# Scores ahead of the output projection, mask ahead of the residual, in the loop of a windowed attention

### Which function is being tuned?

```python
x = x + _L0_xattn_ref(_layernorm(x), ctx, ctx, ...)
x = x + _L0_ffn_ref(_layernorm(x), ...)
x = x + _L1_xattn_ref(_layernorm(x), ctx, ctx, wq, wk, wv, wo)
x = x + _L1_ffn_ref(_layernorm(x), Wr, br, W1, b1, W2, b2)

def _L1_xattn_ref(q, k, v, wq, wk, wv, wo):
    ...                                   # project, heads, rotary
    scores = jnp.einsum('bhqd,bhkd->bhqk', qh, kh) * DH ** (-0.5)
    scores = jnp.where((j <= i) & (j >= i - W), scores, -1e+30)
    probs = jax.nn.softmax(scores, axis=-1)
    out = jnp.einsum('bhqk,bhkd->bhqd', probs, vh)
    return out.transpose(0, 2, 1, 3).reshape(b, l, H * DH) @ wo.T

def _L1_ffn_ref(x, Wr, br, W1, b1, W2, b2):
    expert_idx = jnp.argmax(x @ Wr.T + br, axis=-1)
    ...                                   # the chosen expert's two layers
```

### Which lines change?

In the TensorE's loop the projection of tile t - 1 goes behind the scores of tile t + 3. In the VectorE's loop mask and maximum of tile t + 3 go ahead of the residual of tile t - 1. No instruction is added or taken away, and the waits inside the functions stay as they are.

```diff
@@ VectorE
             for t in range(NT):
                 if t + 1 < NT:
                     normalise(t + 1)
+                if t + 3 < NT:
+                    mask_and_max(t + 3)
                 if t >= 1:
                     residual(t - 1)
-                if t + 3 < NT:
-                    mask_and_max(t + 3)
                 if t >= 1:
                     row_norm(t - 1)
@@ TensorE
             for t in range(NT):
                 turn_probabilities(t)
-                if t >= 1:
-                    project_out(t - 1)
                 if t >= 2:
                     turn_row_norm(t - 2)
                 if t + 3 < NT:
                     scores(t + 3)
+                if t >= 1:
+                    project_out(t - 1)
                 if t == NT - 2:
```

### What did one profiled run look like?

One profiled execution on the slowest core, in us unless ns is written; L12 is line 12 of the kernel. 1 busy time (PEld: TensorE's weight loads), 2 busy tenths in 40 slices (PEclk: granted clock), 3 DMA queues, 4 the chain that ended last, 5 costly groups with the idle time before them and its releaser, 6 DMA issues.

```text
span 229.1 us, 6964 instructions
## 1 busy us (share of the span) xinstructions
PE 176.6 (77%) x2847; PEld 121.9 (53%) x2847; DVE 155.2 (68%) x357; ACT 86.9 (38%) x145; POOL 95.9 (42%) x85
## 2 busy tenths in 40 slices
PE   0489785679999859867974989997988205999990
PEld 0453252223555532423634879886786104899990
DVE  1729999861665539299999998999754450566760
ACT  0865902115343213500024534553542021677740
POOL 6720063244422443089984334344005820055554
PEclk9999997557999997999996799999999755799999
DMA  6999999205779787720000000007921214340000
GB/s 223 395 425 422 419 414 421 109 0 186 229 273 351 317 297 291 286 121 0 9 3 0 6 3 6 3 3 232 429 83 48 94 47 121 112 140 28 20 21 7
DMA packets 7648, 37.77 MB, mean 165 GB/s; under 512 B 1325, under 2 KB 3759, under 8 KB 5053
## 3 DMA queue, kind: packets, MB, share of 16 engines
q1 hardware_dynamic: 6753, 35.75, 40.8%
q0 software_dynamic: 864, 1.58, 2.1%
HBM read 35.74 MB, written 10.59 MB: 202 GB/s over the span
## 4 chain that ended last, share of the span: by engine, by line
PE 51%; DVE 19%; issue 9%; POOL 8%; ACT 6%; DMA 4%; SPq 1%; POOLq 1%; ACTq 0%; DVEq 0%
PE ps L1093 7%; PE ps L1101 6%; PE ps L1033 4%; PE ps L802 4%; PE ps L891 4%; PE ps L969 4%; PE ps L1001 3%; PE ps L909 3%; PE ps L794 3%; POOL r L315 2%; PE ps L901 2%; POOL r L316 2%; DVE r L551 2%; DMA cols<-in_cols 2%; DVE r L550 2%
## 5 line engine op out<-in xcount | busy, mean ns | idle before, releaser
L315 POOL TENSOR_TENSOR r<-r 128x512 f32<-128x512 f32 x13 | 16.6, 1275 | 47.8 <-DVE r L551 47.6
L370 POOL DMA_INDIRECT out<-r,token x15 | 14.8, 984 | 26.7 <-DVE token L762 25.2
L338 POOL TENSOR_TENSOR r<-r,small 128x1024 f32<-128x1024 f32 x8 | 15.3, 1917 | 12.1 <-DVE small L658 12.1
L550 DVE TENSOR_TENSOR r<-ps,con 128x1024 f32<-128x1024 f32 x13 | 15.8, 1218 | 4.8 <-PE ps L802 4.1
L1093 PE MATMUL ps<-r 128*128 128x128 f32 x120 | 18.1, 301 | 1.0 <-ACT r L489 1.0
L767 DVE TENSOR_TENSOR r<-ps,r 128x512 f32<-128x512 f32 x15 | 10.4, 692 | 12.3 <-PE ps L1093 7.0
L455 ACT ACTIVATE r<-r 128x1024 f32<-128x1024 f32 x8 | 8.5, 1059 | 26.5 <-POOL r L338 26.5
L802 PE MATMUL ps<-xnT,wq 128*128 128x512 f32 x32 | 15.5, 613 | 3.0 <-DVE r L551 2.4
L802 PE MATMUL ps<-cxT,wk 128*128 128x512 f32 x32 | 17.6, 682 | 0.0
L1093 PEld LDWEIGHTS ps<-r 128*128 128x128 f32 x120 | 16.6, 216 | 1.6 <-ACT r L489 1.6
L1033 PE MATMUL ps<-wo,xnT 128*128 128x128 f32 x128 | 16.3, 281 | 0.9 <-ACT xnT L483 0.8
(11 more groups left out here) (174 smaller groups left out, 358.8 us busy)
## 6 DMA issues: line engine op xcount, KB each, us to landing
r<-in_w SPq DMA_DIRECT2D x16, 1024.0 KB, 12.3
sorted_x<-in_blank SPq DMA_DIRECT2D x1, 8352.5 KB
r<-in_fw SPq DMA_DIRECT2D x2, 2048.0 KB, 11.0
r<-sorted_x SPq DMA_DIRECT2D x15, 128.5 KB, 2.1
x<-in_x SPq DMA_DIRECT2D x1, 512.0 KB, 3.9
cxT<-in_ctxT SPq DMA_DIRECT2D x1, 512.0 KB, 4.7
wk<-in_wk SPq DMA_DIRECT2D x1, 512.0 KB, 6.4
wv<-in_wv SPq DMA_DIRECT2D x1, 512.0 KB, 7.1
```

The source lines that it names most:

```text
L315: nc.gpsimd.tensor_tensor(dst(n, 2 * c), rc[r][:, 0], rs[r][:, 1], ALU.subtract)
L338: nc.gpsimd.tensor_tensor(sm[:, t % 3], sm[:, t % 3], each(mx1[:, t % 3], S), ALU.subtract).then_inc(s1_shifted, 1)
L370: nc.gpsimd.indirect_dma_start(a["out"], bass.IndirectOffsetOnAxis(token[:, b:b + 1], 0), ysb[:, b], None, bounds_check=T - 1, oob_is_err= ...
L550: nc.vector.tensor_tensor(rc[r].rearrange("p o (b s) -> p (o b) s", s=S), src, over(cos, 16), ALU.mult)
```

### What were the times without the change?

| | before |
|---|---|
| time, median of 3 runs | 229.25 us (227.7 to 229.32) |
| the profiled execution's own time | 231.0 us |
| its span | 229.1 us |
| PE busy over the span | 176.6 us (77%) |
| DVE busy | 155.2 us (68%) |
| ACT busy | 86.9 us (38%) |
| POOL busy | 95.9 us (42%) |
| granted TensorE clock, mean | 0.901 |

### What was predicted before the run?

The prediction took the VectorE as the bound in the changed passes and added about 0.65 us of waiting in each of four, 229.25 + 2.6 = 231.85 us; it predicted 231.8 us, 8 in 10 between 230.0 and 233.4 us.

### What happened to the run time?

The kernel now needs 5.9% more time.

| | before | after |
|---|---|---|
| time, median of 4 runs | 228.5 us (227.5 to 229.3) | 242.7 us (240.0 to 243.7) |
| ratio, 95% interval | | 1.059 (1.047 to 1.070) |
| profiled execution, span | 231.0 us, 229.1 us | 240.0 us, 238.2 us |
| VectorE busy | 155.2 us | 162.1 us |
| TensorE busy | 176.6 us | 176.5 us |

The prediction was 231.8 us (230.0 to 233.4). The direction came as forecast, the size did not: the loss is 13 to 14 us and not 2.6. The profiled execution is the fastest of the four after the change; the one of the kernel before took 2.5 us more than its median.

What follows compares the result with a forecast made beforehand.

Steps and rivals of the forecast that it cites:

- wait for GpSimd's power: Ahead of the VectorE's row norm in four passes: it stands still about 0.65 us each, 2.6 us in all.
- VectorE's waits for the TensorE: In the changed passes: only waiting for scores was forecast, about the same 0.8 us as before.
- The VectorE bounds these passes: Where the change acts: VectorE busy 6.76 us of a 7.00 us pass, TensorE 6.35 us.
- The row norm itself stays at 0.34 us: VectorE's row norm: the forecast gave its own duration no extra time, only the wait ahead of it.
- The waits for the scores stay about the same: VectorE's mask: 0.8 us of waiting may shrink, but scores start after a later attention product, so about the same.
- The attention product starts about 2.5 us later: TensorE, pass t: it must follow the residual's read of bank 0, now behind mask and maximum; the TensorE waits.
- the first part: The claim that the TensorE's attention product starts about 2.5 us later.
- The second part: The claim that the later attention product alone need not lengthen a pass, since the VectorE is the bound.
- The delay reaches the end in full: After the loop: routing and scatter hang on the VectorE, so the 2.6 us should reach the end.

### Why was the prediction right in direction and wrong in size?

The main cause of the measured loss is the VectorE's row norm, an instruction of 0.34 us, which after the change starts 0.07 us behind GpSimd's subtraction and is held until that ends: 1.92 us in each of four passes, 4 x 1.58 = 6.3 us in the trace, about half of the loss. Making GpSimd's subtraction wait for the row norm brought the changed kernel from 242.0 to 236.8 us. Delaying the row norm by about 0.4 us in the kernel before, with the loop's order kept, made that kernel slower by a ratio of 1.029 (1.012 to 1.046), and its row norm took 1.78 us. The rest is the wait for GpSimd's power, which was forecast, and longer waits for the TensorE, whose cause is only in part known.

The Trainium skill, "SBUF — State Buffer", section "Who interferes with whom", says that VectorE and GpSimd share a pair of ports of SBUF, the on-chip memory of the tiles, that an instruction like `tensor_scalar` can take it, and that "Whoever issues first gets the shared pair for the whole instruction; the other **fully blocks** (not throttle)." The trace agrees: ahead of the subtraction the row norm took 0.34 us, behind its start 1.92 us, ending with it. In the other direction the trace shows little: a subtraction that started 0.16 us behind the row norm took 1.94 us instead of 1.90. The section also says that `tensor_reduce` on this chip never contends; the reduction of the normalisation (L662) took 1.21 us with a subtraction running beside it, and 1.21 us without.

The sum of the four changed passes, from the end of one normalisation to a residual four passes on, 38.5 us against 27.4, 11.2 us more:

| term | predicted | measured |
|---|---|---|
| wait for GpSimd's power ahead of the row norm | 2.6 | 2.7 (0.67 + 0.68 + 0.66 + 0.67) |
| row norm held by the subtraction | none | 6.3 |
| VectorE's waits for the TensorE | as before | 2.4 more (0.47 + 0.55 + 1.35 + 1.12 against 0.48 + 0.36 + 0.22) |
| last step of the normalisation, no longer held | none | 0.7 less (1.39 to 1.23, four times) |
| sum | 2.6 | 10.7 of 11.2 |

- The VectorE bounds these passes: right for the last two of the four, at 8.7 us each, where it waited only for the power. In the first two it also waited 3.5 us for the TensorE. The table adds up its busy time and its waits, which says where the longer passes spend their time and not by itself why.
- The row norm loses the mask and maximum that covered GpSimd's power, and waits about 0.65 us a pass for it: right, 0.67 us.
- The row norm itself stays at 0.34 us: wrong, and this is the step that failed. The prediction moved the instruction and kept its price. It asked what the row norm waits for and not what starts beside it: GpSimd's queue has the power and then the subtraction, so an instruction that waits for the power begins together with the subtraction each time. The trace of before held the hint: the last step of the normalisation took 1.39 us or more where a subtraction was still running at its start, and 1.23 us in the run after the change where none was.
- The waits for the scores stay about the same: wrong, 1.8 us instead of 0.8. The residual's wait for the projection, which now comes behind the scores, had no term at all in the prediction: 1.7 us instead of 0.2.
- Together the VectorE's waits for the TensorE grew from 1.1 to 3.5 us, all in the first two changed passes. There the TensorE's granted clock was 0.72 (130 to 136 us) and 0.50 (142 to 148 us) after the change, the projection took 3.1 and 3.8 us instead of 2.05, and the scores stood still once for 2.2 and once for 1.2 us with no releaser in the profile. The kernel before was at full clock by then. With the scores ahead of the projection alone, the clock fell in the same place (0.55). The scores stood still at the same two places, with 46 and 11 of their recorded matmuls left, in all five traces with the TensorE's new order (0.4 to 2.2 us); the kernel before has such moments too (0.5 to 1.2 us), but in its transposes and its attention products. Why the clock falls and the scores stand still was not settled.
- The attention product starts about 2.5 us later, which need not lengthen a pass: the first part was too small, as in the first changed pass it began 3.9 us after the normalisation (136.06 - 132.17) and before 0.3 us (134.38 - 134.07), so 3.6 us later. The second part was not quite right. When the VectorE masked ahead of the residual but took the maximum behind it, the hold and the wait for the power were both gone, and the kernel still measured 1.018 (1.002 to 1.033) of the one before: at full clock a pass took 7.2 us, with the VectorE waiting 0.67 us for the late projection, and in the first two changed passes it waited 7.0 us for the TensorE.
- The delay reaches the end in full: right, 67.5 us from the end of the stretch against 67.7.

The ratio of 1.059 means about 13.4 us, of which the two traces of the changed kernel show 11.2 us in these passes. The remaining 2 us are not traced to a cause. The traced execution of the kernel before, at 231.0 us, was 2.5 us above that kernel's median, so the traces may understate the loss; the executions of the changed kernel also differ in their granted clock (0.88 to 0.91).

Neither half of the change is good alone: with the mask ahead of the residual alone the ratio was 1.063, with the scores ahead of the projection alone 1.048. The first has the held row norm, and its mask waits 5.0 us in all for the scores; in the second the row norm is 0.34 us, but the residual waits 10.4 us in all for the projection that now comes behind the scores.

### What carries over to other kernels?

When an instruction is moved on the VectorE, look at what GpSimd starts in the same moment, above all when both are released by the same event: a short VectorE instruction can take as long as the GpSimd instruction that it meets (here 1.92 us for one of 0.34). An order between the two, even one more wait, can then be worth more than what it costs. And a long instruction between a request to another engine and the use of its answer is cover: before it is taken away, price the round trip and everything that the answer releases on the other side.

### What did the runs show of the hardware beyond that?

- Who starts first decides, by less than 0.2 us: starting 0.17 us ahead of the subtraction the row norm took 0.34 us, and the subtraction 1.94 us instead of 1.90; starting 0.07 us behind it, 1.92 us.
- Not every VectorE instruction is held: a copy of one column (128x1) that started 0.01 us behind the subtraction took 0.15 us (in the kernel whose row norm was delayed), a reduction of 128x1024 took 1.21 us beside it, but a product of two SBUF operands of 128x1024 was held (1.61 us instead of 1.23, in the kernel with one wait more on GpSimd).
- The TensorE, with as many instructions as before, ran at a granted clock of 0.50 from 142 to 148 us, where the kernel before had 1.00; in the 6 us ahead of it, it had been busy 4.42 us, against 5.09 us in the kernel before. Later in the same trace, from 154 to 160 us, it was busy 3.80 us, and the clock stayed at 1.00 behind it; so the fall stays unexplained.
